# One table of side-step positions per engine instead of one shared by all five, in a fused attention, scan and FFN kernel

## The diff under test

The shared digits are replaced by a table of its own for each engine (PE, DVE, ACT, POOL, SP), again for the first batch, the middle six and the last; `pace` takes the engine's name. The steps, their order on each engine, the units and all arithmetic stay. Because engines can now stand at different places, one wait is added on GpSimd, ahead of clearing the end of `val`.

```diff
--- before.py
+++ after.py
@@ -150,19 +150,49 @@
 PREP_EARLY = 20
 EARLY_MERGE = (26, 34, 42, 50, 58)
 VISITS = {
-    "first": "1001050933111001021210021110010210022220211011101011101121221831"
-             "1111101111110221350505676672215213011154020200001000000000101000",
-    "middle": "1101040001300002100605686653404111011111011203211303032111131101"
-              "314110d222121131260505234541516241430041091220000000000200001000",
-    "last": "3000120110002010210105023204210122131101010112114111130000100000"
-            "0000000000000000000000000000000000000000000000000000000000000000",
+    "first": {
+        "PE": "a010410104211100110301201100102004010400012020100460010623403100"
+              "02202010130117106023bf014033001004730205300000011000000002001000",
+        "DVE": "1000156031510121010120120001011010151001200121011112013305022312"
+               "500211010133010706080c550332017300050702101010000201000002001000",
+        "ACT": "g000010031230100000103110120100000430012101201120030142052041020"
+               "6201101202120440068120d60071530410280103110020000000000000020010",
+        "POOL": "0001d01020802011000110001030000202412010000111202024410411500005"
+                "0130201007104311072830g41140271002000011010100000220202031030010",
+        "SP": "zn030m100100001000010102000100000000001100003043020f901000020008"
+              "0c00000000000101000001000000000000801281121010000000020000000100",
+    },
+    "middle": {
+        "PE": "3200110000050000511100p01630130217021011221110117103011420202300"
+              "30030331112120201003081815000050y3080045106100100020100001000000",
+        "DVE": "300002001000006001060b086523220004402310011321012020151313121121"
+               "3112210221121211111121043114071c098b1153129600011001000010000000",
+        "ACT": "1030010000000000703080a66345041311210111600001010120008253011213"
+               "1210311212012212002211231570027050o72107180123000001010000001100",
+        "POOL": "5000010103201011157952200180340101007010202401101332170100110170"
+                "3000003000520400009000600790010680ig01200001001010c0000200001011",
+        "SP": "5002000d63030010200300000003020300041040290070101000000080bc0030"
+              "7100000090000110011001000004ze7750000070091610000000001000000020",
+    },
+    "last": {
+        "PE": "3004000000102010212003010058102002052020100052100312010000000000"
+              "0000000000000000000000100000000000000000001000000000000000000000",
+        "DVE": "1101000004010200300204031114410320121201010111334210010000000000"
+               "0000000000000100000000000000000000000000000000000000000000000000",
+        "ACT": "3300010100100200101062111130234202030000003052202210010000000000"
+               "0000000000100000000000000000000001000000000000000000000000000001",
+        "POOL": "34001000101010000011a0000280000047101000000034210100000000000000"
+                "0000000000000000020000010000010100000010000001000000000000100000",
+        "SP": "1200003000101045050200000130000000010001012100001000100000010001"
+              "0101004100010000080000170100000000000001001000000000000000000000",
+    },
 }
 
 
-def pace(b):
-
-
-    visits = VISITS["first" if b == 0 else "last" if b == B - 1 else "middle"]
+def pace(engine, b):
+
+
+    visits = VISITS["first" if b == 0 else "last" if b == B - 1 else "middle"][engine]
     return [int(n, 36) for n in visits]
 
 
@@ -564,7 +594,7 @@
                 spread_b(K)
             load_z(1)
             for b in range(B):
-                visits = pace(b)
+                visits = pace("SP", b)
                 side = beside(b - 1 if b >= 1 else None, b + 1 if b + 1 < B else None)
                 for k in range(NU):
                     K = b * NU + k
@@ -874,7 +904,7 @@
                             ).then_inc(V.sem, V.mark("neg_a"))
             drain(front)
             for b in range(B):
-                visits = pace(b)
+                visits = pace("DVE", b)
                 side = beside(b - 1 if b >= 1 else None, b + 1 if b + 1 < B else None)
                 for k in range(NU):
                     K = b * NU + k
@@ -948,6 +978,7 @@
                             nc.gpsimd.tensor_tensor(lat[w][:, m], cs[:, j % 2], sn[:, j % 2], ALU.add
                                                     ).then_inc(G.sem, G.mark("lat", n, j))
                     if i == 5:
+                        g.wait_ge(E.sem, E.at("xT_ps", n, CK - 1))
                         nc.gpsimd.memset(val[:, TT * C:TT * C + HD], 0.0).then_inc(G.sem, G.mark("val_end", n))
                     if i in (20, 22):
                         if i == 20:
@@ -1052,7 +1083,7 @@
             make_dBu(0)
             make_dBu(1)
             for b in range(B):
-                visits = pace(b)
+                visits = pace("POOL", b)
                 side = beside(b - 1 if b >= 1 else None, b + 1 if b + 1 < B else None)
                 for k in range(NU):
                     K = b * NU + k
@@ -1317,7 +1348,7 @@
             factors(0, 0)
             factors(0, 1)
             for b in range(B):
-                visits = pace(b)
+                visits = pace("ACT", b)
                 side = beside(b - 1 if b >= 1 else None, b + 1 if b + 1 < B else None)
                 for k in range(NU):
                     K = b * NU + k
@@ -1673,7 +1704,7 @@
             pe.wait_ge(s_w, LOADED)
             drain(front)
             for b in range(B):
-                visits = pace(b)
+                visits = pace("PE", b)
                 side = beside(b - 1 if b >= 1 else None, b + 1 if b + 1 < B else None)
                 for k in range(NU):
                     K = b * NU + k
```

## The computation

```python
x = x + attention(layernorm(x))   # 16 heads, latent 32, rotary, causal softmax over 512 keys
x = x + ffn(layernorm(x))         # 256 -> 704 gate/up, silu, -> 256; inputs and weights rounded to blockwise FP4
x = x + ssm_block(layernorm(x))   # below
x = x + ffn(layernorm(x))         # the same ffn again

def ssm_dir(xs, ...):             # run once forward, once on the reversed sequence
    xc = silu(causal_depthwise_conv(xs, conv_w, conv_b))
    dt, B_ssm, C_ssm = split(xc @ xproj_w)
    dt = softplus(dt @ dt_w + dt_b)
    dA  = exp(dt[..., None] * A)                          # 512 channels x 16 states
    dBu = dt[..., None] * B_ssm[:, :, None, :] * xc[..., None]
    h_t = dA_t * h_(t-1) + dBu_t                          # over the 512 tokens
    y_t = sum over states of h_t * C_t
    return y + xc * D_skip
# ssm_block: layernorm, in_w, both directions, merge_w, gate by silu(z), out_w, residual
```

## Baseline

| what | us |
|---|---|
| median of 3 runs | 3761.82 (3757.72 to 3762.62) |
| profiled execution | 3755.39, its span 3753.5 |
| TensorE matmuls busy | 3250.2 (87%) |
| VectorE busy | 3035.0 (81%) |
| GpSimd busy | 2139.5 (57%) |
| ScalarE busy | 1991.1 (53%) |
| mean granted TensorE clock | 0.961 of full speed |

### Its profile

How to read it: one execution, slowest core, us unless ns; L and a number is a source line. 1 busy time by engine, 2 the same in 40 slices (tenths; PEclk the granted TensorE clock), 3 DMA queues, 4 the chain that set the end, 5 groups by cost and what they waited for, 6 DMA issues and landing times.

```text
span 3753.5 us, 40277 instructions
## 1 busy us (share of the span) xinstructions
PE 3250.2 (87%) x12819; PEld 1728.8 (46%) x12819; DVE 3035.0 (81%) x4258; ACT 1991.1 (53%) x3811; POOL 2139.5 (57%) x1333
## 2 busy tenths in 40 slices
PE   7967988899879998899888998889988999888866
PEld 3633544355434554355443555435543455434323
DVE  5356888986988869888798887898798886989885
ACT  2645665447554565545654466544755456554442
POOL 2016864666555855548545585366655575556691
PEclk9978999999999999999999999999999999999999
DMA  3007645753465544746347453574446554475680
GB/s 95 1 18 261 205 160 196 259 167 132 137 237 198 185 135 150 266 141 208 134 146 273 159 180 119 182 261 160 142 137 225 207 186 129 140 267 198 211 281 31
DMA packets 203667, 649.30 MB, mean 173 GB/s; under 512 B 34237, under 2 KB 45504, under 8 KB 197312
## 3 DMA queue, kind: packets, MB, share of 16 engines
q1 hardware_dynamic: 203456, 646.72, 50.5%
HBM read 595.26 MB, written 51.38 MB: 172 GB/s over the span
## 4 chain that ended last, share of the span: by engine, by line
PE 58%; DVE 19%; issue 9%; ACT 7%; POOL 5%; DMA 1%; SPq 1%; POOLq 0%; DVEq 0%; ACTq 0%
PE banks L1344 24%; PE banks L1613 10%; PE banks L1536 7%; DVE banks L890 6%; PE banks L1349 6%; PE banks L1384 5%; DVE sb_arena L897 4%; PE banks L1512 3%; ACT banks L1311 3%; POOL sb_arena L1026 2%; PE banks L1358 2%; DVE sb_arena L801 2%; ACT sb_arena L1080 2%; DVE sb_arena L606 1%; DMA sb_arena<-rows_bc 1%
## 5 line engine op out<-in xcount | busy, mean ns | idle before, releaser
L1026 POOL TENSOR_TENSOR sb_arena<-sb_arena 128x1024 f32<-128x1024 f32 x512 | 1206.6, 2358 | 461.0 <-PE banks L1613 190.2
L890 DVE TENSOR_TENSOR_SCAN banks<-banks,sb_arena 128x512 f32<-128x512 f32 x999 | 1170.6, 1217 | 193.1 <-ACT banks L1311 143.3
L1311 ACT ACTIVATE banks<-sb_arena,sb_neg_a 128x512 f32<-128x512 f32 x1024 | 665.2, 681 | 913.6 <-DVE sb_arena L897 897.2
L1613 PE MATMUL banks<-sb_arena,sb_ident 128*128 128x512 f32 x1740 | 862.3, 614 | 209.2 <-DVE sb_arena L897 131.5
L1080 ACT ACTIVATE sb_arena<-banks 128x512 f32<-128x512 f32 (+2 forms) x720 | 358.7, 516 | 572.4 <-PE banks L1349 360.3
L897 DVE TENSOR_TENSOR sb_arena<-banks,sb_arena 128x512 f32<-128x512 f32 x999 | 636.8, 679 | 0.0
L1613 PEld LDWEIGHTS banks<-sb_arena,sb_ident 128*128 128x128 f32 x1740 | 317.4, 194 | 587.0 <-DVE sb_arena L897 221.1
L1349 PE MATMUL banks<-sb_ident,sb_arena 128*128 128x128 f32 (+1 forms) x2082 | 342.6, 286 | 184.9 <-POOL sb_arena L931 72.1
L1349 PEld LDWEIGHTS banks<-sb_ident,sb_arena 128*128 128x128 f32 (+1 forms) x2082 | 239.4, 144 | 397.7 <-ACT sb_arena L1080 145.1
L755 DVE TENSOR_REDUCE sb_nmax<-banks 128x1 f32<-128x512 f32 (+3 forms) x352 | 224.9, 639 | 243.4 <-PE banks L1539 243.2
L1344 PE MATMUL banks<-sb_w_gu,sb_arena 128*128 128x352 f32 x1024 | 357.6, 497 | 1.4 <-ACT sb_arena L1080 1.4
(11 more groups left out here) (130 smaller groups left out, 4194.5 us busy)
## 6 DMA issues: line engine op xcount, KB each, us to landing
sb_arena<-rows_bc SPq DMA_DIRECT2D x1024, 512.0 KB, 4.6
kept_xc<-sb_arena SPq DMA_DIRECT2D x16, 1024.0 KB, 4.4
kept_z<-sb_arena SPq DMA_DIRECT2D x16, 1024.0 KB, 4.8
sb_arena<-kept_xc SPq DMA_DIRECT2D x64, 256.0 KB, 5.4
sb_arena<-kept_z SPq DMA_DIRECT2D x63, 256.0 KB, 5.1
kept_zs<-sb_arena SPq DMA_DIRECT2D x8, 1024.0 KB, 4.5
sb_arena<-kept_zs SPq DMA_DIRECT2D x8, 1024.0 KB, 8.9
sb_xin<-in_x SPq DMA_DIRECT2D x8, 512.0 KB, 6.6
```

The costliest lines, as they stand in the source:

```text
L890: v.tensor_tensor_scan(products if e == 1 and shared(K) else factors, factors, products, 0.0, ALU.mult, ALU.add).then_inc(V.sem, V.mark("s ...
L1026: nc.gpsimd.tensor_tensor(dBu[K % SLOTS], u[:, p % 2].unsqueeze(1).to_broadcast([P, 2, T]), rows_b[K % BS], ALU.mult).then_inc(G.sem, G.ma ...
L1311: nc.scalar.activation(psum[:, e], dt[:, (K // NQ) % 2], ACT.Exp, scale=neg_a[:, s, m, 2 * q + e:2 * q + e + 1]).then_inc(A.sem, A.mark("d ...
L1613: mm = pe.matmul(psum[:, YB], ident[:, :], dBu[K % SLOTS][:, e], start=(q == 0 and e == 0), stop=(q == NQ - 1 and e == last))
```

## Forecast, written ahead of the run

VectorE alone sets units without side steps, TensorE's merge matmuls fill the chain later; no engine is full. Waits of 14 and 5 less 6 give 13 us a batch, 78 over six, plus 9: 3762 less 87 is 3675 us, range 3585 to 3785.

## Measured

Change in run time: -3.4%.

| | before | after |
|---|---|---|
| median, us | 3761.51 (3757.72 to 3762.62, 4 runs) | 3632.03 (3629.02 to 3633.03, 4 runs) |
| ratio | | 0.9656, 95% interval 0.9639 to 0.9673 |
| profiled span, us | 3753.5 | 3630.5 |

What follows compares the result with a forecast made beforehand.

Steps and rivals of the forecast that it cites:

- Idle time of VectorE as the thing to win: Middle batches: no engine is full, so a schedule can win VectorE's idle time, 71 to 73 us a batch.
- a fifth of VectorE's idle time or less: Held likeliest: VectorE's waits shrink by this much of its idle time, as both engines still share one pool of work.
- The two waits: VectorE, per middle batch: half the wait for scores (14 of 29 us) and a quarter for factors (5 of 20) go.
- 6 us a batch coming back as new waits: VectorE in a middle batch: 6 us of idle time return as new waits, leaving a gain of 13 us.
- The 9 us for the first and last batch: First and last batch together: another 9 us gained, taken as an estimate.
- Removes no work: Whole kernel: the change removes no work; it moves steps and adds one wait on GpSimd.
- The added wait on GpSimd: GpSimd: the change adds one wait, said to be off the path; no size given.
- The rival: TensorE's 34-step visit delays state sums, GpSimd waits for dBu, scans run dry: 15 us more a batch, 3850; slower 0.17.
- a consumer can now stand later than its producer: Between engines: a consuming step can be placed later than the step producing its input; no separate size given.

## Review

### Why the prediction was right, and where it was mis-sized

**Main cause.** The change is worth 129.5 us (3761.51 to 3632.03), and the own tables of the engines for attention, first FFN and preparation of the six middle batches make most of it: with own digits for these steps alone, and the old shared ones everywhere else, the kernel took 3647.47 us against 3759.46, 112.0 us less. With all of the new tables but attention and FFN at their old places it took 3768.49, so nothing of the gain is left without these two stages. The new places alone do not bring it: attention and FFN at the new places, in one table that all engines share, took 3945.09 us.

**Why the new places need own positions.** In the old table unit 35 (of the 64 in a batch) took 13 attention steps in one visit: 27.2 us in which TensorE was busy 26.6 and VectorE 13.15, 14.0 us of it waiting for scores. The scans that could have filled this idle time stood among the FFN's steps instead, where VectorE was nearly full without waiting (busy 70.6 of 73.2 us in units 40 to 47, mean of the middle batches). The new tables put scans between attention's steps and press the FFN into few units; units 32 to 47 of the fourth batch fell from 148.4 to 101.2 us, units 48 to 55 rose from 63.4 to 94.0. But attention runs around three engines: scores on TensorE, maximum on VectorE, exponential on ScalarE, transposes on TensorE, copy on ScalarE. With scans between its steps and all engines at the same place, each hop also waits for a unit's own work: TensorE's transposes waited 28.1 us for ScalarE's copies, VectorE 24.0 for scores and ScalarE 18.5 for VectorE's products in units 32 to 47 of the fourth batch; with own positions these waits were 7.2, 5.7 and 3.4. That is half of the difference: of the 44.0 us that the shared table cost in this batch against own digits (476.9 against 432.9), 22.3 lie in these units and 12.3 in units 48 to 55, where the preparation stands differently as well. A slower TensorE can be a quarter of it at most: the mean granted clock was 0.944 against 0.955, and TensorE's busy time in the batch rose by 11.2 us, fillers included. The Trainium skill (Trainium Architecture — The Big Picture, "Inside one NeuronCore") says that each engine has its own instruction stream and that engines synchronize only through semaphores; the traces agree, as the same steps, fillers aside, span 447.0 us a batch or 428.0 by where each engine takes them.

**Idle time of VectorE as the thing to win: right.** The prediction named the idle time of VectorE as what a schedule can win, 71 to 73 us a batch. The mean over the six fell from 70.9 to 49.0 us, while the batch went from 447.0 to 428.0; 2.9 us came back as VectorE busy time. It held likeliest that a fifth of VectorE's idle time or less would go; 31% went.

**The two waits: right in size, by luck in the shares.** The prediction took half of VectorE's wait for the attention scores and a quarter of the scan's wait for ScalarE's factors (dA). In the fourth batch the wait for scores fell from 28.8 to 14.0 us, 14.8 where 14 was forecast, and the wait for the factors from 19.2 to 13.1, 6.1 where 5 was forecast (5.2 in the mean of the six middle batches). The waits were the right ones; the half and the quarter were worked out from nothing, so that both came out so close is luck.

**The step that was mis-sized: 6 us a batch coming back as new waits.** New waits did come. In that batch the scan's wait for dBu (its input, from GpSimd) appeared with 4.3 us and the FFN output's wait for TensorE grew from 1.5 to 5.8. But smaller waits of VectorE on TensorE went at the same time: 3.3 to 0.6 for the gated product, 3.0 to none for the rotary products, 2.7 to 0.6 for the merge residual. Its idle time, window less busy time, fell by 20.6 us (70.3 to 49.7), and the two waits by 20.9, so the net return was 0.3 us and not 6. VectorE's busy time rose by 2.7 us, so this batch became 17.9 us shorter (447.1 to 429.2). In the mean a middle batch gained 19.0 us where 13 was forecast (14.8 and 5.2 for the two waits and 1.9 for the rest of the idle time, less 2.9 of busy time), six of them 114 where 78 was. That is 36 of the 43 us between the forecast of 3675 and the measured 3632. The 9 us for the first and last batch were an estimate without a source; 7.1 and 1.9 were measured, by the unit starts.

**"Removes no work": not so, but without effect.** The new table for TensorE drops 214 of 803 filler matmuls. With 204 left out of the kernel before, the time was 3757.75 us, ratio 0.9996 (0.9986 to 1.0005); the fourth batch took 447.1 us with them or without. The added wait on GpSimd was said to be off the path, and it is: the trace of the kernel after shows no idle time ahead of clearing the end of `val`.

**The rival: state sums were held back, at little cost.** The way to the other side was that TensorE's visit of 34 steps holds the state sums back, GpSimd waits longer for free dBu buffers and the scans run dry. In the fourth batch 58 us pass between the last state sum ahead of that visit and the next one. Yet in units 48 to 55 the scan's wait for dBu is 3.4 us, not 15, and GpSimd waits 2.3 us for a free buffer there; it waits 30.8 us for VectorE's rounding ahead of its FFN products. GpSimd's wait for a free buffer did go from 50.0 to 132.3 us over 900, but its longest piece in that batch, 20.5 us, stands at the start of unit 56, after the long visit, and in the kernel before 42.3 us over 900 stood ahead of the same instruction with no releaser shown. The scan's wait for dBu rose from 40.2 to 67.0 us over the whole run, some 3 us a batch. That the four buffers cover the rest fits this, but no run changed their number.

**TensorE's place.** The prediction said that a consumer can now stand later than its producer. By the digits TensorE leads VectorE by 1.08 units in attention, 0.85 in the FFN and 0.76 in the preparation. With own digits for these three stages but TensorE on VectorE's, so without that lead, the kernel took 3882.95 us, 235 us more than the 3647.47 with it; with the lead in attention and FFN alone, in the shared table with the new places, 3914.20 us against 3945.09. So the lead is needed and not sufficient. How the rest divides among ScalarE, GpSimd, SyncE and the place of the preparation stays open, and so does whether offsets alone would have paid at the old places; neither was tried, nor was a single shared table with the preparation at its new place.

### What to carry to other kernels

When two streams of work are woven on engines that each run in order, look for the stretches in which one engine is full and another half empty (here 26.6 against 13.15 us of 27.2) and put the work of the second there. Then let the producer engine run ahead, about a unit here, and place each engine by its own table, since the one closely woven table that was shared by all engines took longer (3945 us) than the coarse weave did (3759). Removing work from an engine that would wait in its place buys nothing (204 fillers here); count the waits of the engine that sets the pace, small ones included.

### What was unexpected

With attention and FFN at the same places on VectorE the kernel took 3945.09 or 3647.47 us, by the order on the other engines and the place of the preparation: 8% of the time, with no engine busier than 90% of the span in either. And GpSimd's wait for a free dBu buffer could grow from 50.0 to 132.3 us in 900 while the kernel became faster.
